# Layer-1 cross attention of a two-layer decoder: four units of eight heads become three parts of twelve, twelve and four plus four heads

## What was changed

- Parts instead of units: part 0 is heads 0 to 11 of sequence 0, part 1 the same of sequence 1, part 2 heads 12 to 15 of both sequences. Keys, rows of queries, maxima and shifts follow. Keys of part 2 are summed from two sets of three matmuls with weights zero outside their half; blocks of keys go from 12 to 9.
- Scores: four row tiles of 32 partitions with three heads each (two in part 2) instead of two of 64 with four. A step has three chunks: 12 score matmuls of 32 rows x 168 columns (112 in part 2) into four banks, single-buffered; the scores of step p wait for the exponential of step p-1. Twelve steps instead of 24.
- Exponentials: one of 125x2016 a step (125x1344 in part 2), 12 instead of 24.
- Values: the same 192 matmuls of 125x112; in parts 0 and 1 the fifth and sixth pair of heads go to two of the four column tiles, alternating by chunk. They follow one step behind the scores.
- Maxima: 18, 18 and 12 matmuls for the parts instead of 12 for each of four units, two pairs a step in the first six steps, one in the next two. 18 now lie ahead of the loop instead of 12.
- The last keys ahead of the loop are gone from it (they are made earlier), and the values are made in other portions.

```diff
-TILES = (..., ((0, 4),) * UNITS)
+TILES = (..., ((0, 6), (0, 6), (0, 4)))
-SCORE_BANKS = (2, 4)
-TILE_HEADS = 4
+PARTS = B + 1
+ROW_TILES, TILE_ROWS = 4, 32
+TILE_HEADS = (3, 3, 2)
+STEP_CHUNKS = 3
+STEPS = NC // STEP_CHUNKS
+SCORE_BANK = 2
+VALUE_SUMS = (6, 7, 6)
+SLOTS_AT = ((1, 2), (3, 4), (5, 6), (7, 8), (9, 10), (11, 12), (13, None), (14, None))

-        def scores1_pair_pe(pe, p):
+        def scores1_step_pe(pe, p):
+            u, c = p // STEPS, p % STEPS * STEP_CHUNKS
+            width = TILE_HEADS[u] * S
             if c == 0:
                 pe.wait_ge(*upto("keys.f", NB * (u + 1)))
                 pe.wait_ge(*upto("ca1.free", pieces(1, u + 1)))
-                pe.wait_ge(*upto("ca1.p", p - 1))
-            for k in range(2):
+                pe.wait_ge(*upto("ca1.p", p))
+            for k in range(STEP_CHUNKS):
                 keys = slice((c + k) * KP, (c + k + 1) * KP)
-                for j in range(2):
-                    mm = pe.matmul(ps[0:KP, SCORE_BANKS[p % 2] + j, k * 2 * QT:(k + 1) * 2 * QT],
-                                   k_t[half(j), u, keys], row_tile(q_full, j, u), start=True, stop=True)
+                for r in range(ROW_TILES):
+                    mm = pe.matmul(ps[0:KP, SCORE_BANK + r, k * width:(k + 1) * width], k_t[row_tile(r), u, keys],
+                                   part(q_full, u)[row_tile(r), r % 2 * width:(r % 2 + 1) * width],
+                                   start=True, stop=True)
             mm.then_inc(sem("ca1.s"), 1)

         def cross1_pe(pe):
-            for p in range(NC * UNITS // 2):
-                u, c = 2 * p // NC, 2 * p % NC
-                scores1_pair_pe(pe, p)
-                if p >= 2:
-                    value_pair_pe(pe, p - 2)
-                if u + 1 < UNITS and c == LAST_PAIR:
+            for p in range(PARTS * STEPS):
+                u, s = p // STEPS, p % STEPS
+                scores1_step_pe(pe, p)
+                maxima1_pair_pe(pe, slots_at(p)[0])
+                if p >= 1:
+                    value_step_pe(pe, p - 1)
+                maxima1_pair_pe(pe, slots_at(p)[1])
+                if s == STEPS - 1 and u + 1 < PARTS:
                     shift1_pe(pe, u + 1)
-                maxima1_pair_pe(pe, p + 1)
...
+        def value_step_pe(pe, n):
+            u, first = n // STEPS, n % STEPS * STEP_CHUNKS
+            chunks, bank = range(first, first + STEP_CHUNKS), VALUE_SUMS[u]
+            pe.wait_ge(*upto("ca1.p", n + 1))
...
+            for c in chunks:
+                for t in range(4):
+                    if u < B:
+                        mm = value_pe(pe, bank, t, 0, u, c, t, probs_of(c, t), c == 0, False)
+                    else:
+                        mm = value_pe(pe, bank, t, 0, t // 2, c, 6 + t % 2, probs_of(c, t), c == 0, c == NC - 1)
+            if u < B:
+                for c in chunks:
+                    for i in range(2):
+                        mm = value_pe(pe, bank, 2 * (c % 2) + i, QT, u, c, 4 + i, probs_of(c, 4 + i), False, c >= NC - 2)
...
         def first_maxima1_pe(pe):
-            values_chunk_pe(pe, 3, (2, 3))
...
-            for k in range(MAXIMA // 2):
+            for k in range(maxima(1, 0) // 2):
...
                 if k == 0:
-                    keys_pe(pe, 11)
-                elif k == 1:
-                    pe.wait_ge(*upto("keys.f", 11))
-                    values_chunk_pe(pe, 4, (0, 1))
...
+                    values_chunk_pe(pe, 3, (3,))
+                elif k < 5:
+                    values_chunk_pe(pe, 4, (k - 1,))
                 else:
-                    keep_clock_pe(pe, 2, 3 * PAIR_CLOCK)
+                    values_chunk_pe(pe, 5, (k - 5,))
```

More of the change, by code:

```diff
@@ L197, in program @@
         q_bd0 = q_bd[:, :].rearrange("p (m r b s) -> p m r b s", m=PAIRS, r=2, b=B)
[L198 to L201, removed]
+        q_base, q_full = q_bd[:, 0:PART_AT[3]], q_bd[:, PART_AT[3]:2 * PART_AT[3]]
+        q_r = sb("q_r", [128, PART_AT[3]], F32R)
+        n4 = sb("n4", [128, 3, 128])
         pmax, nmax = sb("pmax", [128, B, BATCH_TILES, NB + 1]), sb("nmax", [128, B, BATCH_TILES])
-        flat_k = k_bd[:, :, :, :, :].rearrange("p b m r s -> p (b m r s)")
-        pT_pair = [sb(f"pT{i}", [KP, 2 * HS])[:, :] for i in range(DEPTH // 2)] + [flat_k[0:KP, 0:2 * HS]]
-        pT = [pT_pair[i // 2][:, i % 2 * HS:(i % 2 + 1) * HS] for i in range(DEPTH)]
+        pT0 = sb("pT0", [KP, STEP_CHUNKS * 12 * S])
+        pT = [pT0[:, i * HS:(i + 1) * HS] for i in range(DEPTH)]
         p_hi = [sb(f"p_hi{i}", [KP, HS], F32R) for i in range(DEPTH)]
@@ L670, in output_act, with value_pe @@
[L670 to L675, removed]
+        def value_pe(pe, bank, t, at, b, c, pair, probs_, start, stop):
+            return pe.matmul(ps[TILE_COLS * t:TILE_COLS * (t + 1), bank, at:at + QT], vals[:, b, c, pair, :], probs_,
+                             start=start, stop=stop)
@@ new lines, in value_step_pe, with probs_of @@
+        def value_step_pe(pe, n):
[3 more added lines that the diff above has]
+            if u < B:
+                pe.wait_ge(*upto("vals.done", NB * u + chunks[-1] // PB + 1))
+            if n == 0:
+                pe.wait_ge(*upto("vals.ones", 2))
+            if n == 2 * STEPS:
+                pe.wait_ge(*upto("ca1.o", 1))
+            def probs_of(c, pair):
+                at = ((c - first) * (6, 6, 4)[u] + pair) * QT
+                return pT_step[n % 2][:, at:at + QT]
+            for c in chunks:
[4 more added lines that the diff above has]
+                        mm = value_pe(pe, bank, t, 0, t // 2, c, 6 + t % 2, probs_of(c, t), c == 0, c == NC - 1)
+            if u < B:
+                for c in chunks:
+                    for i in range(2):
+                        mm = value_pe(pe, bank, 2 * (c % 2) + i, QT, u, c, 4 + i, probs_of(c, 4 + i), False, c >= NC - 2)
+            mm.then_inc(sem("ca1.pv"), 1)
@@ new lines, in output_act, with output1_act @@
+        def output_act(act, u):
+            e, b = u // B, u % B
+            act.wait_ge(*upto("ca0.pv", NC * (u + 1)))
+            act.copy(o_sb[0:ONE + 1, 8 * e:8 * e + PAIRS, b, 0:S],
+                     ps[0:ONE + 1, 6 + u % 2, 0:HS].rearrange("p (h s) -> p h s", s=S)).then_inc(sem("ca0.o"), 1)
+        def output1_act(act, u):
+            act.wait_ge(*upto("ca1.pv", STEPS * (u + 1)))
+            if u < B:
+                act.copy(o_sb[:, 0:4, u, 0:S], ps[:, VALUE_SUMS[u], 0:2 * QT].rearrange("p (h s) -> p h s", s=S)
+                         ).then_inc(sem("ca1.o"), 1)
+                return
+            act.wait_ge(*upto("o_zero", 1))
+            for b in range(B):
+                act.copy(o_sb[half(b), 4:6, b, 0:S], ps[half(b), VALUE_SUMS[u], 0:QT].rearrange("p (h s) -> p h s", s=S)
+                         ).then_inc(sem("ca1.o"), 1)
@@ L699, in heads0_cross_dve, with pick_pe @@
                               den[:, of].unsqueeze(2).broadcast_to([128, GH, DH0]), ALU.mult).then_inc(sem("ca0.on"), 1)
[L701 to L706, removed]
+        def pick_pe(pe, e):
+            pe.wait_ge(*upto("ca1.o", (2, 4)[e]))
+            width = (GROUPS + 2, 2)[e] * (DH1 + 1)
             for r in range(2):
[L708 to L712, removed]
+                at = r * width
+                for slot, pick in (((r, v_pick), (2 + r, v_pick2)), ((4 + r, v_pick2),))[e]:
+                    k = pick.shape[2]
+                    mm = pe.matmul(ps[:, PICK_BANKS[e], at:at + k], o_sb[:, slot, :, :].rearrange("p b s -> p (b s)"),
+                                   pick[:, r, :], start=True, stop=True)
+                    at += k
+            mm.then_inc(sem("ca1.heads"), 1)
         def picked_dve(dve, e):
-            of = slice(8 * e, 8 * e + 8)
-            src = ps[:, PICK_BANKS[e], 0:2 * PICK].rearrange("p (r t d) -> p r t d", r=2, t=GROUPS)
+            of, pairs = (slice(0, 12), slice(12, 16))[e], (6, 2)[e]
+            src = ps[:, PICK_BANKS[e], 0:2 * pairs * (DH1 + 1)].rearrange("p (r t d) -> p r t d", r=2, t=pairs)
             inv = den[:, of].rearrange("p (r t) -> p r t", r=2)
@@ L855, in cross1_act @@
         def cross1_act(act):
[L856 to L861, removed]
+            for p in range(PARTS * STEPS):
+                exp_step_act(act, p)
+                if p > 0 and p % STEPS == 0:
+                    output1_act(act, p // STEPS - 1)
+            output1_act(act, PARTS - 1)
         def cross0_dve(dve):
@@ L882, in cross1_dve @@
             maxima1_pair_dve(dve, 0)
-            for p in range(NC * UNITS // 2):
-                u, c = 2 * p // NC, 2 * p % NC
-                if u + 1 < UNITS and c == LAST_PAIR:
+            for p in range(PARTS * STEPS):
+                u, s = p // STEPS, p % STEPS
+                for slot in slots_at(p):
+                    maxima1_pair_dve(dve, slot)
+                if s == STEPS - 1 and u + 1 < PARTS:
                     negated1_dve(dve, u + 1)
                     shift1_dve(dve, u + 1)
-                maxima1_pair_dve(dve, p + 1)
```

(140 more changed lines are left out.)

127 lines of the change are left out of this document (55 added, 72 removed).

## What the kernel has to compute

```python
scale = HD ** (-0.5)                      # HD = 8, H = 16
q = (h @ q_w + q_b).reshape(B, T, H, HD)  # T = 56
k = (enc @ k_w + k_b).reshape(B, S, H, HD)  # S = 1500
v = (enc @ v_w + v_b).reshape(B, S, H, HD)
attn = einsum('bhtd,bhsd->bhts', q, k) * scale
attn = where(enc_mask, -inf, attn)
attn = softmax(attn)
ca = einsum('bhts,bhsd->bhtd', attn, v)
x = x + ca @ out_w + out_b
```

## The kernel as it stood

| | |
|---|---|
| median of 3 runs | 213.11 us (212.95 to 213.54) |
| the profiled execution, its own time | 213.36 us |
| its span, slowest core | 211.5 us (all cores 209.7 to 211.5) |
| granted TensorE clock | 1.0 of full speed in nearly every slice |
| PE, weight load, DVE, ACT, POOL busy | 92%, 74%, 55%, 55%, 29% |
| chain that ended last | PE 80%, DVE 11%, DMA 4%; largest line L1084 (layer-1 scores) 8% |
| one exponential of 448 columns (layer 0) and of 896 (layer 1) | 0.545 us, 0.918 us |
| maxima of unit 0, VectorE | from 144.78 to 153.2 us |
| layer-1 loop: last shift for unit 0 added, last value sum ended | 154.6 us, 200.6 us |
| busy from 154.6 to 198.0 (43.4 us) | PE 41.72, PE weight load 29.91, DVE 24.85, ACT 21.40 us |

### Its profile

The page is one execution under the profiler, slowest core; times in us unless marked ns, Lnnn a source line. Parts: engine busy times, 40 slices in busy tenths (PEclk is TensorE's granted clock), DMA queues, the critical chain, the costliest instruction groups (busy, mean ns, idle before and its releaser), DMA issues.

```text
span 211.5 us, 3913 instructions; the slowest of 8 cores (209.7 to 211.5 us)
## 1 busy us (share of the span) xinstructions
PE 194.3 (92%) x1584; PEld 156.0 (74%) x1584; DVE 115.8 (55%) x216; ACT 117.0 (55%) x206; POOL 61.3 (29%) x80
## 2 busy tenths in 40 slices
PE   0398979899999999999999999999999999989994
PEld 0386967678788788888887894797767676766794
DVE  4038776977867564742233347645876675750031
ACT  2036456487678776677993582543335454535522
POOL 6701046985424313231452430318000000000010
PEclk9999999999999999999999999999999999999999
DMA  5999880000000000000000000000000000000000
GB/s 92 294 315 306 170 290 19 3 3 2 0 3 0 0 0 3 0 0 0 0 5 0 0 0 3 0 0 3 2 0 3 0 3 0 3 0 3 3 0 12
DMA packets 3457, 8.16 MB, mean 39 GB/s; under 512 B 784, under 2 KB 1408, under 8 KB 3440
## 3 DMA queue, kind: packets, MB, share of 16 engines
q1 hardware_dynamic: 3152, 7.84, 12.8%
q10 hardware_dynamic: 288, 0.08, 0.2%
HBM read 7.85 MB, written 0.07 MB: 37 GB/s over the span
## 4 chain that ended last, share of the span: by engine, by line
PE 80%; DVE 11%; DMA 4%; issue 2%; ACT 2%; POOL 0%; ACTq 0%; DVEq 0%; POOLq 0%
PE ps L1084 8%; PE ps L996 5%; PE ps L665 5%; PE ps L601 5%; PE ps L594 5%; PE ps L646 4%; PE ps L595 4%; PE ps L648 4%; PE ps L647 4%; DMA cols<-in_cols 4%; PE ps L513 3%; DVE pmax L533 3%; PE ps L1157 3%; PE ps L343 3%; PE ps L1158 2%
## 5 line engine op out<-in xcount | busy, mean ns | idle before, releaser
L626 POOL TENSOR_TENSOR p_lo<-pT,p_hi 125x448 fp32r<-125x448 f32 x20 | 23.9, 1193 | 41.1 <-ACT p_hi L622 41.1
L609 ACT ACTIVATE pT<-ps 125x448 f32<-125x448 f32 x48 | 26.1, 545 | 13.6 <-PE ps L601 12.6
L622 ACT CAST p_hi<-pT 125x448 fp32r<-125x448 f32 x48 | 27.2, 568 | 1.4
L1023 DVE TENSOR_REDUCE pmax<-ps 112x1 f32<-112x500 f32 x36 | 22.7, 673 | 8.1 <-PE ps L996 7.9
L540 DVE TENSOR_REDUCE pmax<-ps 128x1 f32<-128x500 f32 x30 | 19.9, 676 | 11.9 <-PE ps L513 11.9
L314 POOL TENSOR_TENSOR rstd<-var,neg_half 128x1 f32<-128x1 f32 x6 | 3.3, 558 | 78.9 <-DVE var L296 78.9
L616 ACT ACTIVATE pT<-ps 125x896 f32<-125x896 f32 x16 | 14.7, 918 | 19.2 <-PE ps L1084 19.2
L1084 PE MATMUL ps<-q_bd,k_t 64*125 64x224 f32 x192 | 24.7, 357 | 0.5 <-issue 0.5
L626 DVE TENSOR_TENSOR p_lo<-pT,p_hi 125x448 fp32r<-125x448 f32 x28 | 18.2, 651 | 12.3 <-ACT p_hi L622 11.9
L1084 PEld LDWEIGHTS ps<-q_bd,k_t 64*125 64x125 f32 x192 | 18.6, 183 | 1.7 <-issue 1.2
L594 PE MATMUL ps<-q_lo,c_hi 96*125 96x448 f32 x48 | 18.2, 379 | 0.0
(11 more groups left out here) (183 smaller groups left out, 380.3 us busy)
## 6 DMA issues: line engine op xcount, KB each, us to landing
ctxa<-in_ctx SPq DMA_DIRECT2D x2, 594.0 KB, 11.5
full<-in_full SPq DMA_DIRECT2D x1, 522.0 KB, 13.4
sa_wq<-in_sa_wq SPq DMA_DIRECT2D x1, 512.0 KB, 7.3
sa_wk<-in_sa_wk SPq DMA_DIRECT2D x1, 512.0 KB, 8.4
sa_wv<-in_sa_wv SPq DMA_DIRECT2D x1, 512.0 KB, 9.3
sa_wo<-in_sa_wo SPq DMA_DIRECT2D x1, 512.0 KB, 10.1
ca_wq<-in_ca_wq SPq DMA_DIRECT2D x1, 512.0 KB, 14.7
ca_wo<-in_ca_wo SPq DMA_DIRECT2D x1, 512.0 KB, 19.8
```

Source lines behind the costliest of these rows:

```text
L609: act.activation(pT[g % DEPTH], ps[0:KP, 2 + g % 3, 0:HS], ACT.Exp, scale=scale).then_inc(sem(n + ".p"), 1)
L622: act.copy(p_hi[g % DEPTH][:, :], pT[g % DEPTH][:, :]).then_inc(sem("ca0.ph"), 1)
L626: eng.tensor_tensor(p_lo[g % DEPTH][:, :], pT[g % DEPTH][:, :], p_hi[g % DEPTH][:, :].bitcast(F32), ALU.subtract).then_inc(sem("ca0" + sig ...
L1023: dve.tensor_reduce(pmax[0:QT, u % B, t, k:k + 1], ps[0:QT, g % 2, 0:BLK], AX.X, ALU.max).then_inc(sem("ca1.free"), 1)
```

## On the chip

Change in run time: +1.4%.

The changed kernel takes 216.12 us (median of 4 runs, 215.42 to 216.89), the kernel before 213.05 us beside it. The ratio is 1.014, with a 95% interval of 1.0102 to 1.0179: slower by 1.0 to 1.8%. The profiled spans are 212.3 to 214.2 us by core (before 209.7 to 211.5), and the mean granted clock is 0.960 to 0.968 on every core, where it was 0.999 or 1.000.

A forecast was written before the change was run, and what follows sets the result against it. TensorE was taken to bound the old loop; after the change TensorE bounds six steps, scores plus exponential the others. Loop 6 us saved, 2.8 and 1.2 given back, net 2 us: 211.2 us, range 208.0 to 216.0.

The forecast's parts named there:

- the last pair of maxima is reduced with nothing behind it on TensorE, 2 us: Loop, ahead of a shift: the last maxima are reduced while TensorE has nothing behind them, 2 us.
- the longer reductions of the first maxima: Ahead of the loop: 9 instead of 6 pairs on the path, 1.2 us each on VectorE, 2.8 us lost.
- score matmuls of a step, 12 of 32 rows x 168: Loop step: 504 columns streamed through each row tile for three chunks, about 1.05 us.
- the same in the last part, 112 columns: Loop steps of the last part: 336 score columns streamed through each row tile, 0.7 us.
- value matmuls of a step, parts 0 and 1: Loop step: TensorE's 1.4 us beside scores and maxima; value matmuls stay 192 in all.
- exponential of 2016, of 1344 columns: Loop step: one exponential, alternating with the scores, 1.85 us for 2016 columns, some 1.3 us for 1344.
- step with two pairs of maxima: Six loop steps: TensorE has 1.05 + 1.4 + 2 x 0.5 = 3.4 us, longer than scores and exponential, together 20.5.
- loop, with all the terms above: Whole layer-1 loop: 40.0 us against 46 before, 6 us saved.
- keys and output copies: Double key matmuls in the self-attention gaps and two output copies at the end: 1.2 us lost together.
- weight loads of different row tiles that don't overlap: Rival, score loads: 2.3 instead of 1.05 us a step, some 223 us, half of it 217; slower overall 0.26.
- ScalarE, called busy for little over half of the loop before: Kernel before, layer-1 loop: VectorE and ScalarE busy little over half of 43.4 us.

The follow-up runs named there:

- the kernel with two fillers: The changed kernel with six matmuls on zeros ahead of the first shift and six ahead of the second: 212.40 us, ratio 0.9954 to the kernel before.

## Looking back

### Why the prediction was wrong

Forecast were 211.2 us and a kernel 2 us faster; it took 216.12 us, 3.1 us more than the kernel before, just above the range of 208.0 to 216.0.

The main cause: **TensorE's clock fell to half, because the change leaves TensorE idle ahead of the first two shifts.** The changed kernel is idle there for 1.4 and 1.6 us, and its granted clock is 0.50 for some 17 us in all on core 4 (a mean of 0.960 over 214.2 us is 0.040 x 214.2 / 0.5). With matmuls on zeros put into these two gaps the same kernel took 212.4 us, and with more of them in the first step of the loop 211.7 us, at a clock of 1.000 on all cores. By the ratios to the kernel before (1.014 and 0.9923) the low clock cost 2.2%, about 4.6 us, which is more than the whole slowdown. This is net of 1.1 us that the matmuls on zeros in the first step cost themselves. The two gaps account for 1.9% (1.014 to 0.9954), the rest comes from shorter waits of TensorE in the first step. The reverse holds as well: the kernel before has six matmuls on zeros ahead of its first shift, and with only these taken out it took 215.4 us, 2.1 us more, and its clock fell on seven of eight cores.

The step that failed: the pricing of TensorE's idle time by its length alone, with nothing for the clock. The prediction saw one of the two gaps, the one in the loop ahead of the second shift ("the last pair of maxima is reduced with nothing behind it on TensorE, 2 us"), and its length came out right: 2.1 us from the last maxima to the shift, 1.6 of them idle. But for the matmuls behind it the prediction took lengths from rows at the full clock, and on core 4 the next scores took 2.06 us instead of 1.14. The other gap, ahead of the first shift, it didn't see: it counted the longer reductions of the first maxima (2.8 us) and not that TensorE would have nothing to do at their end. That the diff drops the six matmuls on zeros at this place, in a kernel whose granted clock was 1.0 throughout, was to be read as a warning.

The Trainium skill, page "TensorE: Matmul & The Clock Gate", section "Part 1: The HAM clock gate", says that the throttled state is the default and that activity releases it, with two levels, full and half. This case agrees: the stretches show 1.00 or 0.50, or a mean of the two where a change falls inside them, and filling the gaps brings 1.00 back.

The other terms, read where the clock was full (core 4 of the kernel with two fillers, against core 4 of the kernel before):

| term | forecast | measured |
|---|---|---|
| score matmuls of a step, 12 of 32 rows x 168 | 1.05 us | 1.14 us |
| the same in the last part, 112 columns | 0.7 us | 0.92 us |
| value matmuls of a step, parts 0 and 1 | 1.4 us | 1.15 to 1.17 us |
| exponential of 2016, of 1344 columns | 1.85, 1.3 us | 1.85, 1.29 us |
| step with two pairs of maxima | 3.4 us | 3.3 us |
| last maxima of part 1 to its shift | 2 us | 2.1 us |
| loop, with all the terms above | 6 us saved | 5.4 us saved (first to last exponential, 44.05 to 38.62 us) |
| first maxima to first exponential | 2.8 us lost | 2.4 us lost (11.13 to 13.54 us) |
| keys and output copies | 1.2 us lost | 0.1 us at the end; the first maxima start about 0.4 us later (medians of the cores 143.49 and 143.86 us) |
| fall of the clock | none | on core 4 6.4 us (70.18 us from the first maxima to the end, 63.80 with two fillers) |

The loop, the first maxima, and the keys and copies together give a gain of some 2.5 us, where the prediction had 2. The kernel with every gap filled agrees: it was 1.6 us faster than the kernel before, with 1.1 us of matmuls on zeros on its path. In part misses cancelled in the sum: the loop saved 0.6 us less than forecast and 1.1 us less was given back, and within a step the scores were longer and the values shorter than forecast. Why the scores of the last part took 0.92 and not 0.7 us was not looked into.

The rival that the prediction named, weight loads of different row tiles that don't overlap, did not come: 24 loads of 125 columns took 0.88 us of a step, 37 ns each, where a single one lasts 182 ns at the full clock. Loads of four row tiles run beside each other as the matmuls do. The price put on this rival was also too low by its own figures: 2.3 instead of 1.05 us a step is 15 us over twelve steps and not 12. And ScalarE, called busy for little over half of the loop before, was busy for 21.40 of 43.4 us, a little under half, which changes nothing here.

The Trainium skill, page "TensorEngine Tiling (Array Packing)", section "Overview", gives a speedup of "Up to 4×" where the small dimension is at most 32, and "Up to 2×" where it is at most 64. From two tiles of 64 rows to four of 32 the trace shows nearly the other 2x: 12 matmuls of 168 columns in 1.14 us against 4 of 224 in 0.92 to 1.06 us. Per column that is 0.57 ns against 1.03 to 1.18.

What stays open: why, with the same waits, the clock falls on some cores and not on others, and on other cores in the next execution. It wasn't tried to order the maxima so that the gaps don't arise (a maxima pair earlier and a step's values behind the last one, as in the loop before), which would save the gap itself too.

### What to carry to other kernels

An idle gap of TensorE has two prices: its length, and what the matmuls behind it cost if the clock falls. In this kernel 1.4 us of idle time ahead of the first shift were followed by some 10 us at half clock. So when a change makes TensorE's work shorter, look where it now waits for a slower engine, price the work behind that wait at either clock, and where the diff drops matmuls that compute nothing, ask first what they were holding up. Look at the granted clock of each core before reading anything else in a profile that came out slower than forecast: here, where the clock was full, the loop saved 5.4 of the 6 us forecast. And the slowest core is the time: with two gaps filled the clock fell on only two to six of the eight cores in an execution, and the slowest was one of these each time.

### What the runs showed of the hardware

- Idle time of 1.4 to 1.6 us ahead of a shift was enough for the clock to fall to 0.50, with 64-row scores behind it (7 cores of 8) and with 32-row ones (all 8 in the changed kernel). In the first step it took less: with a wait of 0.77 us and smaller ones between matmuls (TensorE busy for 2.14 of 3.00 us) it fell on four cores of eight and stayed at 1.00 on the others. Ahead of the third shift of the changed kernel 0.55 us of idle time, and 0.53 behind it, left it at 1.00 on all eight cores.
- Once fallen, the clock stayed at 0.50 although TensorE was then busy all the time: in the second step of part 0 it was busy 4.90 of 4.90 us at a mean clock of 0.56.
- Matmuls on zeros, which compute nothing, hold the clock up: 12 of them in two gaps gave back 1.9% of the kernel's time. They cost nothing where TensorE was waiting anyway (1.78 us from the last values to the first shift with six of them, 1.77 without), and 1.1 us where eight of them stood on the path.
- The four row tiles of 32 rows ran side by side with no loss to their weight loads: 24 of them took 0.88 us, where 8 over two row tiles of 64 took 0.67 to 0.88.
